# Masked attention weights: a second VectorE multiply in place of the cast of the rounded half

## What was changed

In `attend`, VectorE's multiply writes its product straight into the rounded half. When that is done, the same multiply is made a second time, in float32 and in place, and then the rounded half is subtracted from it as before. The cast is gone. The rounded half is announced to TensorE (`attn_hi_done`) after the first instruction of the three, where it was after the second. Nothing else is touched.

```diff
@@ attend @@
                 dve.wait_ge(exp_done, i * 4 + nth(item) + 1)
+                hi, lo = probsT[s][:, 0, 0:4 * P], probsT[s][:, 1, 0:4 * P]
+                vec.tensor_tensor(hi, blocks_flat(scores[s]), blocks_flat(adjT[s]), ALU.mult).then_inc(attn_hi_done[s], 1)
+                dve.wait_ge(attn_hi_done[s], i * 2 + l + 1)
                 step(vec.tensor_tensor(blocks_flat(scores[s]), blocks_flat(scores[s]), blocks_flat(adjT[s]), ALU.mult))
                 settle()
-                hi, lo = probsT[s][:, 0, 0:4 * P], probsT[s][:, 1, 0:4 * P]
-                vec.tensor_copy(hi, blocks_flat(scores[s])).then_inc(attn_hi_done[s], 1)
-                dve.wait_ge(attn_hi_done[s], i * 2 + l + 1)
                 vec.tensor_tensor(lo, blocks_flat(scores[s]), hi, ALU.subtract).then_inc(probsT_ready, 1)
```

## The computation

```python
for l in range(2):                                   # layers 0 and 1 of the kernel
    m_left  = einsum('bsh,oh->bso', h, W_left[l])
    m_right = einsum('bsh,oh->bso', h, W_right[l])
    u_left  = einsum('bih,bjh->bij', h, m_left) / sqrt(384)
    u_right = einsum('bih,bjh->bij', h, m_right) / sqrt(384)
    u = u_left * adj_tri + u_left * diag_mask + u_right * swapaxes(adj_tri, 1, 2)
    delta_exp_u = exp(u) * adj                       # the multiply that the change touches
    attention = delta_exp_u / (sum(delta_exp_u, axis=2, keepdims=True) + 1e-10)
    h_lin = einsum('bsh,oh->bso', h, W_lin[l]) + b_lin[l]
    h = relu(_layer_norm(matmul(attention, h_lin), ln_a[l], ln_b[l]))
x = _layernorm(x + h)
# layers 2 and 3: a softmax attention with the same adjacency, left/self/right values
x = _layernorm(x + second_block(x, adj))
```

## Baseline

| what | value |
|---|---|
| time, median of 3 runs | 2010.57 us (2010.14 to 2011.23) |
| the profiled execution's own time | 2011.37 us |
| its span | 2009.4 us |
| TensorE matmuls, busy | 1991.8 us (99%) |
| VectorE, busy | 1531.2 us (76%) |
| ScalarE, busy | 1082.1 us (54%) |
| GpSimd, busy | 205.2 us (10%) |
| share of the chain that ended last: TensorE, VectorE, DMA | 96%, 2%, 1% |
| granted TensorE clock | 0.998 |

### Its profile

One profiled execution on the slowest core, in us unless ns is written; L12 is line 12 of the kernel. 1 busy time (PEld: TensorE's weight loads), 2 busy tenths in 40 slices (PEclk: granted clock), 3 DMA queues, 4 the chain that ended last, 5 costly groups with the idle time before them and its releaser, 6 DMA issues.

```text
span 2009.4 us, 36287 instructions
## 1 busy us (share of the span) xinstructions
PE 1991.8 (99%) x13004; PEld 1974.7 (98%) x13004; DVE 1531.2 (76%) x4434; ACT 1082.1 (54%) x2403; POOL 205.2 (10%) x426
## 2 busy tenths in 40 slices
PE   9999999999999999999999999999999999999997
PEld 8999999999999999999999999999999999999997
DVE  7777777777777867778677786777867777677777
ACT  6554655556554564555645555465464644646454
POOL 0101010110101101010010100101001010010111
PEclk9999999999999999999999999999999999999999
DMA  6110110101101001010100101001010010101100
GB/s 222 46 56 17 33 40 17 56 17 33 40 17 56 25 24 41 17 56 25 37 28 17 56 25 48 17 19 54 24 48 25 26 47 17 48 24 32 40 1 16
DMA packets 62272, 74.69 MB, mean 37 GB/s; under 512 B 3856, under 2 KB 61840, under 8 KB 61968
## 3 DMA queue, kind: packets, MB, share of 16 engines
q1 hardware_dynamic: 62096, 72.37, 11.2%
HBM read 59.77 MB, written 12.58 MB: 36 GB/s over the span
## 4 chain that ended last, share of the span: by engine, by line
PE 96%; DVE 2%; DMA 1%; issue 0%; SPq 0%; ACT 0%; POOL 0%; POOLq 0%; DVEq 0%
PE gemm_ps L521 49%; PE ctx_ps L664 17%; PE gemm_ps L572 13%; PE turn_ps L521 7%; PE gemm_ps L577 7%; PE turn_ps L646 3%; PE turn_ps L633 1%; DVE small L983 0%; DMA x_in<-xT_dram 0%; SPq L467 0%; DMA x_mid<-w_dram 0%; DVE arena L1056 0%; DVE arena L1030 0%; DVE arena L1044 0%; DVE proj L879 0%
## 5 line engine op out<-in xcount | busy, mean ns | idle before, releaser
L521 PE MATMUL gemm_ps<-w_hi,hT 128*128 128x384 f32 x3072 | 843.6, 339 | 0.9 <-issue 0.9
L521 PEld LDWEIGHTS gemm_ps<-w_hi,hT 128*128 128x128 f32 x3072 | 562.1, 188 | 2.3 <-issue 1.0
L521 PE MATMUL gemm_ps<-w_lo,hT 128*128 128x384 f32 x1536 | 519.4, 338 | 0.0
L1191 POOL TENSOR_TENSOR small<-small,exps 128x2 f32<-128x2 f32 (+1 forms) x194 | 143.8, 741 | 1742.8 <-DVE small L1115 714.4
L664 PE MATMUL ctx_ps<-val,probsT 128*128 128x386 f32 x1344 | 311.4, 339 | 0.2 <-DVE val L879 0.2
L521 PEld LDWEIGHTS gemm_ps<-w_lo,hT 128*128 128x128 f32 x1536 | 289.0, 188 | 0.0
L755 ACT CAST proj<-gemm_ps 128x512 fp32r<-128x512 f32 x192 | 112.6, 587 | 324.9 <-PE gemm_ps L577 324.7
L572 PE MATMUL gemm_ps<-hT,w_hi 128*128 128x256 f32 x1152 | 282.2, 282 | 0.1
L572 PE MATMUL gemm_ps<-hT,w_lo 128*128 128x256 f32 x1152 | 281.8, 281 | 0.0
L750 ACT COPY gemm_ps<-bias_rows 128x384 f32<-128x384 f32 x512 | 241.0, 490 | 22.9 <-DVE val L879 18.8
L664 PEld LDWEIGHTS ctx_ps<-val,probsT 128*128 128x128 f32 x1344 | 239.3, 189 | 2.3 <-DVE val L879 0.5
(11 more groups left out here) (96 smaller groups left out, 2690.5 us busy)
## 6 DMA issues: line engine op xcount, KB each, us to landing
x_in<-x_dram SPq DMA_DIRECT2D x32, 384.0 KB, 3.1
out_dram<-arena SPq DMA_DIRECT2D x31, 384.0 KB, 2.4
arena<-xT_dram SPq DMA_DIRECT2D x30, 384.0 KB, 3.2
adj<-adj_dram SPq DMA_DIRECT2D x32, 256.0 KB, 2.7
adjT<-adjT_dram SPq DMA_DIRECT2D x32, 256.0 KB, 3.0
sym<-side_dram SPq DMA_DIRECT2D x32, 256.0 KB, 3.7
x_mid<-w_dram SPq DMA_DIRECT2D x28, 192.0 KB, 3.4
arena<-w_dram SPq DMA_DIRECT2D x8, 192.0 KB, 4.0
```

Of the source, the lines that this page charges most:

```text
L521: ins = nc.tensor.matmul(out, st, mv, start=(fresh and done == 0), stop=(done == len(first + last) - 1), skip_group_check=not fresh)
L1191: gp.tensor_tensor(dst, src, exponent, ALU.pow).then_inc(pow_done, 1)
```

## Measured

The kernel needs nearly the same time, 0.21% more.

| | before | after |
|---|---|---|
| time, median of 20 runs | 2010.34 us (2009.69 to 2011.60) | 2014.53 us (2013.46 to 2015.42) |
| ratio, with its 95% interval | | 1.0021 (1.0014 to 1.0027) |
| span of the profiled execution | 2009.4 us | 2013.4 us |
| TensorE matmuls, busy | 1991.8 us | 1993.9 us |
| VectorE, busy | 1531.2 us | 1544.2 us |

The kernel became 4.19 us slower, which is 0.21%. The interval leaves open on which side of the 0.2% of the prediction's chances the loss lies, but not that there is one, and 2014.53 us is outside the forecast range.

What follows compares the result with a forecast made beforehand. TensorE was taken to bound the kernel; only the beginning's context wait (0.26 us) and perhaps one or two input waits would grow, so 2010.57 + 0.3 gave about 2010.9 us, range 2010.2 to 2012.6.

Steps and rivals of the forecast that it cites:

- the 0.2% of the prediction's chances: Whole kernel's time: faster by over 0.2% with chance 0.02, within 0.2% with 0.91, slower with 0.07.
- What bounds the kernel: Where the change acts, TensorE bounds, busy 99% of the span; VectorE's work matters only if it ends or makes a TensorE wait.
- The price of the change: Each attention on VectorE: a 690 ns multiply replaces the 427 ns cast, 0.26 us more, 16.8 us over 64.
- That the rounded half comes sooner and buys nothing: Attention's rounded half: ready about 0.46 us sooner, without gain, since TensorE was not waiting for it.
- That no context product in the steady part sees the delay: Steady part: remainder 0.26 us later never reaches TensorE, being read about 1.1 us into the context; VectorE's 1.69 us idle swallows it.
- that term of the sum: At the beginning, the one context wait, on the value split queued right behind the attention, grows by 0.26 us.
- The rival that the prediction named: One of four attentions per pair has a tight VectorE queue behind it: 16 x 0.26 = 4.2 us, 2014.8 us; slower's chance 0.07.

## Afterwards

### Why the prediction was wrong

**What bounds the kernel: right.** TensorE bounds it, and VectorE's work counts only where it ends a wait of TensorE's. With the change in three of the four attentions of each pair of graphs, 48 x 0.27 or some 13 us of added VectorE work, the kernel took 2010.92 us against 2010.79.

**The price of the change: right.** Forecast was 0.26 us more of VectorE per attention, since a multiply of 690 ns replaces a cast of 427 ns. Measured were 693 ns for the new second multiply and 689 ns for the one that writes the rounded type. The Trainium skill, "VectorE: DVE Perf Modes", section "The perf-mode tier table (the rule you actually need)", has a float32 copy from and to SBUF at twice the rate and a float32 `tensor_tensor` at the plain rate. The traces go the same way, though not by the full factor of two: 427 ns for the cast of 512 columns, 689 to 693 ns for the two-input instructions.

**That the rounded half comes sooner and buys nothing: not contradicted.** In layer 1, stream 0 it came at 1051.07 us, 1.04 us before its context began, and TensorE still finished the context later.

**That no context product in the steady part sees the delay: wrong, and this is the step that failed.** The prediction took the slack of one of the four context products of a pair, that of layer 0, stream 1 at 1036 us, where the attention's remainder had 1.1 us to spare and VectorE then idled for 1.69 us, and let it stand for all four. In the steady part it looked at only one of the things that the change makes late, the attention's own remainder (the weights less their rounded half). The first thing due in layer 1, stream 0 is another: the remainder of the values, the product's other operand, which VectorE splits off right behind this attention, and which the context product wants after four matmuls and not after six. The prediction had named this wait for the first pair, where it read 0.2 us once in the list of the matmuls' waits, and took it that there was none elsewhere. In layer 1, stream 0 this split was already just too late before the change: it ended at 1049.68 + 0.55 = 1050.23 us, while the fourth weight load of the product had ended at 1050.16, and the fifth started only at 1050.28. So nearly all of the added 0.26 us went through: after the change the product took 2.447 us where it had taken 2.193.

**The main cause of the 4.19 us.** In each of the 15 pairs behind the first, the context product of layer 1, stream 0 waits on TensorE for the values' split, which is queued on VectorE behind the attention that the change made longer. That product grew from 2.193 to 2.447 us, 3.92 us over 15 pairs. With the change put into this one attention alone the kernel took 3.75 us more than before; with the change everywhere but there, 0.13 us more; with the whole change and the split moved between the two multiplies the product took 2.120 us and the kernel 2009.62 us, against 2010.79 before.

**The rest of the account.** In the two profiled executions the first context product starts at 26.20 us before and 26.69 us after. Of these 0.49 us most arose ahead of the first attention, where the two kernels do the same; that part belongs to these executions and not to the change. The first pair adds about 0.3 us. Its first context product, at 26 to 27 us, waits for the same kind of split, and the prediction added 0.26 us there. It took 2.64 us before and 2.77 after, but this product differs as much from one execution to the next: 2.57 us with this attention as before, 2.86 and 2.29 us with it changed. So no run shows that term of the sum. From pair 2 on the offset grows by 3.25 us, although the product named above grew by 3.92: some 0.7 us is given back in pieces of 5 to 30 ns at other places, which were not followed further. Whether the medians of many runs hold such a return is open, since with the change in the one attention alone they show 3.75 us.

**The rival that the prediction named was what happened.** "In one of the four attentions of each of the 16 pairs the VectorE queue behind it is tight", at 16 x 0.26 = 4.2 us and 2014.8 us, was the strongest case on the slower side, which had a chance of 0.07. The traces show the wait in 15 pairs and not in 16, and 3.92 us of it beside a measured loss of 4.19; that the rival's 4.2 us fits so closely is in part chance. The place could be found in the trace of before. In the chain that ended last, the context at 1036 us takes 2.13 us and the one at 1049.77 us takes 2.19 us, for the same twelve matmuls. Here the longer row was a wait that ended within it: with the split moved ahead the product took 2.120 us. And the page of before has 2.3 us of idle time ahead of the context's weight loads, where the matmuls' row has 0.2.

### What to carry to other kernels

An instruction made longer on an engine that is not the bottleneck delays what is queued behind it, until an idle stretch of that engine takes the delay up, so look not only at who reads its result but also at who waits for the next few instructions of that queue. Check the slack at each repeat of the pattern in a period, since one of four may have none; compare the time from start to start of equal groups of matmuls, and read the weight loads' waits beside the matmuls', because a wait of 0.25 us was booked mostly as the matmuls' busy time here and was missing from their list. Where such a place is found, try the awaited instruction further ahead in the queue: here that gave back the whole loss, with the added work still in place.

### What the runs showed of the hardware

A wait of TensorE that made a product 0.25 us longer, 15 times, left nothing in the list of its matmuls' waits: the only one there for the values' split (L879), 0.4 us, is the first pair's. The busy time of the same 1344 matmuls rose from 311.4 to 314.4 us. The wait stands openly in the weight loads, whose idle time for this split went from 0.5 us in one wait to 6.5 us in 16; in the middle of the run it is 0.39 us before the fifth load of the product.

Writing a product straight into the rounded type costs VectorE nothing beyond the multiply: 689 ns into fp32r, 693 ns into float32, both for 128 x 512.
